# Second cross attention of a two-layer decoder: maximum products behind the weighting, and the sums of the softmax shared by GpSimd and VectorE

## The edit

The maximum products of a head keep their number. The K items go in the order of the two tail chunks first and then the others, and the M items are spread over steps 1 to 24, two in most steps and three in steps 7 to 12; the first two of a step stand behind the weighting, a third ahead of it (in step 4 all ahead of it). Of the key tiles 0 to 49, VectorE adds up every third one (2, 5, ..., 47: 16 tiles, 15 additions) in a tile of its own, `p_more`, at the end of the step that scores it, and GpSimd the other 34 and the short last one in `p_sum`. U multiplies both sums with ones, accumulating in PSUM, and stands in step 4 instead of 3; Y is in step 6 instead of 5. ScalarE waits for whichever engine reads the buffer that it is about to overwrite.

```diff
-    order = [OWN, 0, OWN + 1, *range(1, OWN)]
+    order = [*range(OWN, NCH), *range(OWN)]
...
-    N_SUM = NT - 2
+    by_vector = [t for t in range(NT - 1) if t % 3 == 2]
+    by_pool = [t for t in range(NT - 1) if t % 3 != 2]
+    N_SUM, N_MORE = len(by_pool) - 1, len(by_vector) - 1
...
             if ends:
-                steps[3 if sums else 1][post] += [("U", 0, 0)]
-                steps[5 if sums else 4][post] += [("Y", 0, 0)]
+                steps[4 if sums else 1][post] += [("U", 0, 0)]
             if fills and sums:
                 steps[0][pre] += [("Q", 0, 0)]
-                for c in order:
-                    steps[1 + 2 * (c - OWN) if c >= OWN else 2 * c + 2][pre] += [("K", c, 0)]
-                for n in range(NCH * NTOK // 2):
-                    step = steps[2 + n * (NJ - 3) // (NCH * NTOK // 2)]
-                    step[mid if len(step[mid]) < 2 else post] += [("M", order[n // 4], n % 4)]
+                for n, c in enumerate(order):
+                    steps[n if c >= OWN else 2 * c + 2][pre] += [("K", c, 0)]
+                maxima = [("M", c, m) for c in order for m in range(NTOK // 2)]
+                for j in range(1, NJ - 1):
+                    here = {4: 1, 6: 1}.get(j, 2) if j <= 6 else -(-len(maxima) // (NJ - 1 - j))
+                    for k in range(here):
+                        steps[j][mid if j == 4 or k >= 2 else post] += [maxima.pop(0)]
                 steps[NJ - 1][post] += [("T", 0, 0)]
+            if ends:
+                steps[6 if sums else 4][post] += [("Y", 0, 0)]
...
+        p_more = s.sb("p_more", [P, 2, T])
...
                         pe.wait_ge(S["fold_done"], at_.heads(1, 0))
-                        for h in range(2):
-                            last = pe.matmul(ring[h * GROUP:(h + 1) * GROUP, b, 0, :], ones[:], p_sum[:, prev, cols(h)],
-                                             start=True, stop=True, skip_group_check=True)
+                        pe.wait_ge(S["more_done"], at_.heads(N_MORE, 0))
+                        for k, sums in enumerate((p_sum, p_more)):
+                            for h in range(2):
+                                last = pe.matmul(ring[h * GROUP:(h + 1) * GROUP, b, 0, :], ones[:],
+                                                 sums[:, prev, cols(h)], start=(k == 0), stop=(k == 1),
+                                                 skip_group_check=True)
...
-                        if t >= RING:
-                            act.wait_ge(S["sum_done"], at_.heads(N_SUM, max(1, t - RING)))
-                        elif t == RING - 1:
+                        old, back = (t - RING, 0) if t >= RING else (t - RING + NT, 1)
+                        if old == NT - 1:
                             act.wait_ge(S["fold_done"], at_.heads(1, 0))
+                        elif old in by_vector:
+                            act.wait_ge(S["more_done"],
+                                        at_.heads(N_MORE, max(1, by_vector.index(old)) - back * N_MORE))
                         else:
-                            act.wait_ge(S["sum_done"], at_.heads(N_SUM, t - RING + 2))
+                            act.wait_ge(S["sum_done"], at_.heads(N_SUM, max(1, by_pool.index(old)) - back * N_SUM))
...
-                for t in range(1, NT - 1):
+                for n, t in enumerate(by_pool[1:]):
...
+                    for t in pairs[j] if part_.sums else ():
+                        if t not in by_vector[1:]:
+                            continue
+                        n = by_vector.index(t)
+                        dve.wait_ge(S["exp_done"], at_.heads(2 * NT, 2 * (t + 1)))
+                        if n == 1:
+                            dve.wait_ge(S["o_done"], at_.heads(1, 1 if at_.head == 0 else 0))
+                            first_in = p_full[:, at_.buffer(by_vector[0]), :]
+                        else:
+                            dve.wait_ge(S["more_done"], at_.heads(N_MORE, n - 1))
+                            first_in = p_more[:, e, :]
+                        dve.tensor_tensor(p_more[:, e, :], first_in, p_full[:, at_.buffer(t), :], ALU.add)\
+                           .then_inc(S["more_done"], 1)
```

More of the change, by code:

```diff
@@ L780, in __init__ @@
             if ends:
-                steps[3 if sums else 1][post] += [("U", 0, 0)]
-                steps[5 if sums else 4][post] += [("Y", 0, 0)]
+                steps[4 if sums else 1][post] += [("U", 0, 0)]
             if fills and sums:
                 steps[0][pre] += [("Q", 0, 0)]
-                for c in order:
-                    steps[1 + 2 * (c - OWN) if c >= OWN else 2 * c + 2][pre] += [("K", c, 0)]
-                for n in range(NCH * NTOK // 2):
-                    step = steps[2 + n * (NJ - 3) // (NCH * NTOK // 2)]
-                    step[mid if len(step[mid]) < 2 else post] += [("M", order[n // 4], n % 4)]
-                steps[NJ - 1][post] += [("T", 0, 0)]
+                for n, c in enumerate(order):
[5 more added lines that the diff above has]
+                        steps[j][mid if j == 4 or k >= 2 else post] += [maxima.pop(0)]
+                assert not maxima
+                steps[NJ - 1][post] += [("T", 0, 0)]
+            if ends:
+                steps[6 if sums else 4][post] += [("Y", 0, 0)]
+            if fills and sums:
+                where = {item: (j, k) for j, step in enumerate(steps) for k, items in enumerate(step) for item in items}
+                for n, c in enumerate(order):
+                    assert where["K", c, 0] < where["M", c, 0]
+                    assert n + 3 >= NCH or where["M", c, NTOK // 2 - 1] < where["K", order[n + 3], 0]
             elif fills:
@@ L853, in cross_attention_stage @@
                  "ring_free", "hi_done", "copy_done", "v_done", "top_done", "s_ps", "exp_done", "sum_done",
-                 "fold_done", "pv_done", "acc_free", "inv_done", "o_done", "y_sum")
+                 "more_done", "fold_done", "pv_done", "acc_free", "inv_done", "o_done", "y_sum")
         S = {n: s.sem(n) for n in names}
@@ L1151, in body @@
                 e = at_.e
-                for t in range(1, NT - 1):
+                for n, t in enumerate(by_pool[1:]):
                     pool.wait_ge(S["exp_done"], at_.heads(2 * NT, 2 * (t + 1)))
-                    if t == 1:
+                    if n == 0:
                         pool.wait_ge(S["o_done"], at_.heads(1, 1 if at_.head == 0 else 0))
-                        first_in = p_full[:, at_.buffer(0), :]
+                        first_in = p_full[:, at_.buffer(by_pool[0]), :]
                     else:
-                        pool.wait_ge(S["sum_done"], at_.heads(N_SUM, t - 1))
+                        pool.wait_ge(S["sum_done"], at_.heads(N_SUM, n))
                         first_in = p_sum[:, e, :]
@@ L1181, in body @@
                 hi = 0
-                for step in part_.steps:
+                for j, step in enumerate(part_.steps):
                     for l, kind, c, t in [it for items in step for it in items]:
```

## What the kernel has to compute

```python
def _L1_xattn_ref(x, context, Wq, Wk, Wv, Wo, bo):
    B, N, D_MODEL, H, DH = (2, 256, 128, 16, 64)
    SCALE = DH ** (-0.5)
    b, n, _ = x.shape                 # here 1, 1024
    m = context.shape[1]              # here 6404
    q = (x @ Wq).reshape(b, n, H, DH)
    k = (context @ Wk * SCALE).reshape(b, m, H, DH)
    v = (context @ Wv).reshape(b, m, H, DH)
    scores = jnp.einsum('bihd,bjhd->bhij', q, k)
    attn = jax.nn.softmax(scores, axis=-1)
    out = jnp.einsum('bhij,bjhd->bihd', attn, v)
    out = out.transpose(0, 2, 1, 3).reshape(b, n, H * DH)
    return out @ Wo + bo
```

## The kernel as it stood

| what | value |
| --- | --- |
| time, median of 3 runs | 5598.53 us (5596.75 to 5602.74) |
| profiled execution: time, span | 5582.32 us, 5580.0 us |
| TensorE busy over the span | 4551.0 us (82%) |
| VectorE busy | 2846.9 us (51%) |
| ScalarE busy | 2558.4 us (46%) |
| GpSimd busy | 2765.0 us (50%) |
| mean granted TensorE clock | 0.897 |

### Its profile

One profiled execution on the slowest core, in us unless ns is written; L12 is line 12 of the kernel. 1 busy time (PEld: TensorE's weight loads), 2 busy tenths in 40 slices (PEclk: granted clock), 3 DMA queues, 4 the chain that ended last, 5 costly groups with the idle time before them and its releaser, 6 DMA issues. The chain is left out here.

```text
span 5580.0 us, 68492 instructions
## 1 busy us (share of the span) xinstructions
PE 4551.0 (82%) x21823; PEld 2232.3 (40%) x21823; DVE 2846.9 (51%) x3426; ACT 2558.4 (46%) x4400; POOL 2765.0 (50%) x1598
## 2 busy tenths in 40 slices
PE   6898676777677777769869998999999999999883
PEld 2333343434343443423334444444444444444431
DVE  3666464736364646535654444444444444444505
ACT  1444463636363645415525545445444444444540
POOL 0000453525352535300008777777777777777790
PEclk6777798989898999957869999999999999999996
DMA  0000000000000000000010000000000000000000
GB/s 16 3 2 0 31 12 10 12 10 1 21 1 21 1 19 2 1 10 1 1 29 2 1 3 3 3 3 1 4 1 3 3 3 3 1 4 1 1 1 8
DMA packets 18027, 34.97 MB, mean 6 GB/s; under 512 B 3418, under 2 KB 12250, under 8 KB 16746
## 3 DMA queue, kind: packets, MB, share of 16 engines
q1 hardware_dynamic: 17642, 30.22, 1.7%
HBM read 29.69 MB, written 0.52 MB: 5 GB/s over the span
## 5 line engine op out<-in xcount | busy, mean ns | idle before, releaser
L1160 POOL TENSOR_TENSOR xat_p_sum<-xat_p_sum,xat_p_full 128x1024 f32<-128x1024 f32 x768 | 1823.4, 2374 | 527.9 <-ACT xat_p_full L1110 497.1
L1110 ACT ACTIVATE xat_p_full<-xat_sc 128x512 f32<-128x512 f32 (+1 forms) x1632 | 870.1, 594 | 978.0 <-PE xat_sc L1020 943.7
L1202 DVE TENSOR_REDUCE xat_part<-xat_ring 128x2 f32<-128x1024 f32 (+1 forms) x832 | 950.2, 1181 | 579.5 <-PE xat_ring L980 570.9
L1006 PE MATMUL xat_acc<-xat_p_full,xat_v 128*64 128x512 f32 (+1 forms) x3264 | 807.8, 615 | 0.0
L1019 PE MATMUL xat_sc<-xat_q_hh,xat_k_hl 128*128 128x512 f32 (+1 forms) x1632 | 779.0, 477 | 14.9 <-ACT xat_p_full L1110 13.5
L1020 PE MATMUL xat_sc<-xat_q_lm,xat_k_h 128*128 128x512 f32 (+1 forms) x1632 | 645.1, 395 | 0.0
L978 PE MATMUL xat_ring<-xat_k_hl,xat_q_hh 64*128 64x512 f32 (+1 forms) x832 | 382.7, 490 | 231.0 <-DVE xat_k_hl L1199 205.4
L1697 POOL TENSOR_TENSOR loc_weights_n<-loc_probs,loc_rinv 128x512 f32<-128x512 f32 (+1 forms) x384 | 303.3, 810 | 458.6 <-DVE loc_rinv L1793 305.0
L1019 PEld LDWEIGHTS xat_sc<-xat_q_hh,xat_k_hl 128*128 128x128 f32 (+1 forms) x1632 | 303.9, 186 | 416.9 <-issue 252.7
L1681 POOL TENSOR_TENSOR loc_sind<-loc_qk,loc_tab 128x512 f32<-128x512 f32 x192 | 238.6, 1265 | 453.8 <-DVE loc_ss L1737 453.8
L1476 PE MATMUL loc_pr<-loc_w_qkv,loc_xs 128*128 128x512 f32 x576 | 364.0, 766 | 102.4 <-DVE loc_cosd L1744 56.4
(11 more groups left out here) (393 smaller groups left out, 7171.7 us busy)
## 6 DMA issues: line engine op xcount, KB each, us to landing
loc_w_qkv<-in_L_ffn_w SPq DMA_DIRECT2D x6, 1536.0 KB, 7.3
loc_w_o<-in_L_ffn_wo SPq DMA_DIRECT2D x6, 512.0 KB, 3.2
xat_ctxT<-in_ctxT SPq DMA_DIRECT2D x12, 256.0 KB, 2.7
xat_w_qk<-in_L_xattn_wqk SPq DMA_DIRECT2D x16, 128.0 KB, 2.0
loc_w<-in_L_ffn_w SPq DMA_DIRECT2D x6, 341.0 KB, 2.9
loc_w<-in_L_ffn_w SPq DMA_DIRECT2D x6, 192.0 KB, 2.3
loc_rope<-in_rope SPq DMA_DIRECT2D x1, 1024.0 KB
xat_w_o<-in_L_xattn_wo SPq DMA_DIRECT2D x16, 64.0 KB, 1.8
```

What stands on the lines that cost most here:

```text
L1006: last = pe.matmul(acc[h * GROUP:(h + 1) * GROUP, :], v[0:size, t, e * GROUP:(e + 1) * GROUP], p_full[0:size, (e * NT + t) % RING, cols(h) ...
L1110: act.activation(p_full[0:size, at_.buffer(t), cols(h)], sc[0:size, n % 3, :], ACT.Exp, scale=GROUP ** -0.5).then_inc(S["exp_done"], 1)
L1160: pool.tensor_tensor(p_sum[:, e, :], first_in, p_full[:, at_.buffer(t), :], ALU.add)\
L1202: ins = dve.tensor_reduce(part[:, 2 * t:2 * t + 2, c], ring[:, b, :, 0:chunks[c][1]], AX.X, ALU.max)
```

## Measured

Faster: a run takes 2.3% less time than it did.

The changed kernel takes 5464.84 us (median of 4 runs, 5455.15 to 5485.82), the kernel before 5597.64 us on the same chip: a ratio of 0.9768, 95% interval 0.9738 to 0.9797. The profiled execution has a span of 5462.2 us, 117.8 us less than before. The traces explain the 117.8.

What follows compares the result with a forecast made beforehand. The prediction took TensorE to bound the second cross attention, with GpSimd setting the pace in head 15. Its terms, -181 - 21 + 14 + 45 = -143 us, gave about 5450 us, between 5390 and 5510.

Steps and rivals of the forecast that it cites:

- The waits of the products: On TensorE, maximum products no longer wait for VectorE's subtraction inside their step: 12.0 us a head, fifteen heads, -181 us.
- Head 15: In this head, without products to make, GpSimd's additions fall from 50 to 34 and TensorE needs about 105 us: -21 us.
- The second pair of matmuls: On TensorE, four more records of 592 ns for the sums, two running together: 0.9 to 1.2 us a head, +14 us.
- Waits behind VectorE's additions: Products wait where a step has three maxima and an addition on VectorE, with two ring slots: 3 us a head, +45 us.
- The prediction's rival: VectorE's additions delay the maxima behind them, costing TensorE a microsecond or more each: 225 us, about 5635; slower had 0.07.
- the comparison of sums per step: VectorE's additions, 20 to 40 us a head on top of 76, fit 147 on average; steps with three maxima are tight.

## Looking back

### Why the total came out close, and which two terms were wrong

The change made the kernel 2.3% faster (5464.84 against 5597.64 us) because TensorE, which sets the pace of 15 of the 16 heads, no longer waits in the middle of a step for VectorE's subtraction, which writes the low part of the key chunk just projected: the new order alone takes 17.7 us off a head. And it is only 2.3% because VectorE's new additions, waiting for GpSimd's, hold up the subtractions and maxima behind them, which gives 10.4 us a head back. A head is timed here from its first addition on GpSimd to that of the next. With the order of the items changed alone the kernel took 5333.78 us, a ratio of 0.9554; with the sums split alone it took 5600.16 us, 1.0028. Both of these ran on another chip than the whole change; the kernel before took 5586.73 us there.

The prediction was 5450 us, a sum of four terms. Two were right and two were wrong in opposite directions, so that the total owes its closeness to luck: with either of the two alone put right it would have been about 5365 or 5560 us, outside the predicted range of 5390 to 5510. With what was measured the sum is -266 - 21 + 14 + 156 = -117 us, and the spans of the two profiled executions differ by 117.8.

- **The waits of the products (predicted -181 us): mis-sized, 266.** The prediction took the 12.0 us a head that the trace of before showed as TensorE's wait for the subtraction. With the order alone a head fell from 159.3 to 141.6 us, by 17.7, 15 times. TensorE's idle time in 1400 us fell from 129.8 to 14.2 us, or from 14.8 to 1.4 us a head: with the waits on that one row went nearly all others, the short chunks' and those behind the reciprocal. The prediction had put all of these at nothing. The rest, some 4.4 us a head, is busy time of TensorE (144.6 to 140.2 us a head, by records whose ends are modelled). The mean record of a weighting matmul fell from 621 to 605 ns and that of a product from 486 to 455; whether this comes from matmuls that follow each other without a wait was not isolated.
- **Head 15 (predicted -21 us): right, 21.0.** GpSimd's 50 additions paced it (119.27 us busy of 126.3); with 34 TensorE does, at 105.3. The prediction gave its 105 without a full sum; the trace of before had TensorE busy for 104.64 us in this head. With the order alone head 15 stayed at 126.1, so this gain is the split's.
- **The second pair of matmuls (predicted +14 us): right.** In the trace the second pair starts 0.86 to 0.88 us after the first in each of the 16 heads. With GpSimd's additions cut to 8 columns a head took 142.5 us, 0.9 more than with the order alone, for the pair and VectorE's additions together, so neither can have cost more there.
- **Waits behind VectorE's additions (predicted +45 us, 3 us a head): mis-sized, 156.** Between the order alone (141.6) and the whole change (152.9) lie 11.3 us a head, 10.4 without the pair of matmuls, 15 times. Of these 7.5 are idle time of TensorE (82.2 us in 1400 in the whole change, against 14.2) and the rest is busy time. The prediction's rival, a microsecond of TensorE for each of the 15 additions, was nearer to this (0.69 each) than its own allowance (0.2 each).

The step that failed in the first term is that one row of waits was taken for all that the new order could give: 12.0 us a head of a gain of 17.7. The step that failed in the last term is the comparison of sums per step: VectorE's work was set against TensorE's, and only the steps with three maxima looked tight. The additions were longer than allowed for, too: 3.1 us at the median where the prediction had 1.4 to 2.7. What counts is when the addition ends. It stands in VectorE's queue right ahead of the next chunk's subtraction, and its 3.1 us put that subtraction behind the time at which TensorE wants the slot of the PSUM ring that the subtraction frees, in steps with two maxima too (1.05 us of waiting at 4120.15). In a step with three, an addition waited from 4041.29 us until GpSimd's ended at 4043.51, and TensorE then stood 0.95 and 0.75 us.

The length of the addition is shown to be GpSimd's doing. Of 138 additions in 1400 us of the whole change, the 92 that start while GpSimd adds take 2.41 to 3.32 us, the other 46 take 1.21 to 1.23. With GpSimd's additions cut to 8 columns, VectorE's of 1024 columns took 1.21 to 1.23 us each, and the cost was gone. With VectorE's cut to 8 columns beside GpSimd's full ones, they still took 2147 ns at the median (153 at the least), yet a head took 144.2 us, only 1.7 over the 142.5. So, by the comparison of these two runs with the whole change, a delay of some 2 us is mostly taken up by the slack of the queue, and the further microsecond, to 3.1, costs most of the 10.4. The Trainium skill, in "SBUF — State Buffer", section "SBUF: two separate sides", calls the port pair of these two engines "an exclusive lock, not a bandwidth split": a VectorE instruction with two SBUF inputs and a GpSimd instruction that reads SBUF exclude each other, and the one that starts first keeps the pair to its end. The trace agrees on both sides: 3.30 us for the addition that started 0.14 us after GpSimd's, 1.23 us for the one that started first. The maxima, which read PSUM, took 1.22 us before and after.

That GpSimd's pace had held back the other 15 heads as well is excluded: with all 50 additions on it and the new order it was busy 1178.64 of 1400 us, and TensorE idled 14.

### What to carry to other kernels

Read what a moved instruction delays in the queue of the engine that receives it, not that engine's busy share: VectorE was busy 1037 of 1400 us after the change and still cost TensorE 10.4 us a head. Work that two engines exclude each other from, here additions of two SBUF operands on VectorE and GpSimd, paid here only where the engine that had the work set the pace (GpSimd in head 15, 21 us) and not where it had time left (the other heads). Where a wait is removed from the bounding engine, one row of waits does not bound the gain: here the row was 12.0 us a head, the engine's whole idle time 14.8, and the gain 17.7, as its busy time fell too. A split in head 15 alone on top of the new order was not tried.

### What the runs showed of the hardware that was not expected

- An addition of 8 columns on VectorE took 2147 ns at the median beside GpSimd's additions of 2.38 us, and 153 ns at the least: it waits for about a whole GpSimd instruction.
- The same split of the sums cost VectorE 1.49 us an addition in the old order and 2.46 us in the new one, where 92 of 138 additions started while GpSimd was adding, against 51 of 129: whether the two engines collide depends on when the additions become ready. Why the new order makes them meet more often was not isolated.
- An addition of 1024 columns with both operands in SBUF took 1.23 us alone, no longer than a maximum over as many columns in PSUM (1.22); the prediction had 1.4 as its lowest.
